# First self attention of a decoder: where the bias products of a unit's second item stand in the order of TensorE

## The edit

The four bias products of an item move into a function. They are issued right ahead of the item's own scores for items 0, 2 and 3; those of item 1 are issued behind those of item 0, ahead of the wait for the copies of the maxima and of item 0's scores. The waits for the banks go with the bias products. Nothing is computed otherwise.

```diff
+            def place_bias(p, s, n):
+
+                if n >= 3:
+                    pe.wait_ge(exp_done, n - 2)
+                table = k.U[:, 2 * p + s, 0:S]
+                for c in range(4):
+                    both = bass.AP(tensor=table.tensor, offset=table.offset + 224 - 32 * c,
+                                   ap=[table.ap[0], [-128, QT], [1, S]])
+                    nc.tensor.matmul(SCORE[n % 3][32 * c:32 * (c + 1), :], k.FLIP[:, :], both, start=True, stop=False,
+                                     skip_group_check=True)
+
             def scores(u, i):
                 n, s = 4 * u + i, i % 2
                 b, p = batch_of(2 * u + i // 2)
                 if bias and b == 0 and s == 0:
                     front.wait_for_tables(pe, p)
-                if n >= 3:
+                bank = SCORE[n % 3]
+                if bias:
+                    if i != 1:
+                        place_bias(p, s, n)
+                    if i == 0:
+                        place_bias(p, 1, n + 1)
+                elif n >= 3:
                     pe.wait_ge(exp_done, n - 2)
-                bank = SCORE[n % 3]
-                for c in range(4 if bias else 0):
-                    table = k.U[:, 2 * p + s, 0:S]
-                    both = bass.AP(tensor=table.tensor, offset=table.offset + 224 - 32 * c,
-                                   ap=[table.ap[0], [-128, QT], [1, S]])
-                    nc.tensor.matmul(bank[32 * c:32 * (c + 1), :], k.FLIP[:, :], both, start=True, stop=False,
-                                     skip_group_check=True)
                 ahead = wait_for_grain(u + 2, i) if u + 2 < UNITS else None
                 if i == 0:
                     pe.wait_ge(m_rows, u + 1)
```

## What the kernel has to compute

```python
# x (8, 256, 128), 16 heads of 8
x = x + _L0_attn_ref(_layernorm(x), Wq, Wk, Wv, Wo, rel_emb)      # touched here
x = x + _L0_xattn_ref(_layernorm(x), ctx_1024, mask, ...)
x = x + _L0_ffn_ref(_layernorm(x), w_gate, w_gate_up, w_down)

def _L0_attn_ref(hidden_states, Wq, Wk, Wv, Wo, rel_emb):
    q, k, v = shape(hidden_states @ Wq.T), shape(hidden_states @ Wk.T), shape(hidden_states @ Wv.T)
    position_bias = compute_bias(rel_emb, s, s)                   # (1, 16, 256, 256)
    scores = einsum('bhqd,bhkd->bhqk', q, k) * SCALING + position_bias
    attn = softmax(scores, axis=-1)
    ctx = einsum('bhqk,bhkd->bqhd', attn, v)
    return ctx.reshape(b, s, D_MODEL) @ Wo.T
```

## Baseline

| what | before |
|---|---|
| median of 3 runs | 1254.29 us (1253.43 to 1262.91) |
| the profiled execution: own time, span | 1261.19 us, 1259.3 us |
| mean granted TensorE clock over the span | 0.929 |
| stretch 46 to 60 us: TensorE busy, granted clock | 11.94 of 14 us, 0.54 |
| stretch 100 to 120 us: TensorE, VectorE, ScalarE busy | 18.91, 16.07, 17.82 of 20 us, clock 1.00 |
| bias products in the whole kernel | 512, 46.2 to 179.4 us |

### Its profile

How to read it: one execution, slowest core, us unless ns; L and a number is a source line. 1 busy time by engine, 2 the same in 40 slices (tenths; PEclk the granted TensorE clock), 3 DMA queues, 4 the chain that set the end, 5 groups by cost and what they waited for, 6 DMA issues and landing times. The chain is left out here.

```text
span 1259.3 us, 32719 instructions
## 1 busy us (share of the span) xinstructions
PE 1061.4 (84%) x11548; PEld 571.8 (45%) x11548; DVE 987.4 (78%) x2786; ACT 858.6 (68%) x1759; POOL 407.2 (32%) x838
## 2 busy tenths in 40 slices
PE   5899984799999999999999999996678879349993
PEld 2444433244444444444444444443334436338882
DVE  7577855688889888898888988993779967766664
ACT  3488862187888878888788887885379955325553
POOL 4222113223050230512305133002533425636661
PEclk8799997699999999999999999999879989669997
DMA  7932215613324133231332303100462031201113
GB/s 192 206 76 60 48 42 131 164 48 90 81 52 114 34 92 79 60 106 34 96 75 67 99 8 98 48 2 8 116 137 69 14 113 50 84 13 45 48 47 115
DMA packets 90178, 96.35 MB, mean 77 GB/s; under 512 B 18569, under 2 KB 76337, under 8 KB 90018
## 3 DMA queue, kind: packets, MB, share of 16 engines
q1 hardware_dynamic: 85922, 87.96, 28.0%
q0 software_dynamic: 2496, 5.12, 1.5%
q10 hardware_dynamic: 1600, 1.18, 0.3%
HBM read 67.62 MB, written 27.82 MB: 76 GB/s over the span
## 5 line engine op out<-in xcount | busy, mean ns | idle before, releaser
L1606 DVE TENSOR_REDUCE MG<-bank 128x1 f32<-128x401 f32 (+1 forms) x1024 | 515.4, 566 | 71.1 <-PE bank L1385 69.5
L1525 ACT ACTIVATE PT<-bank 128x512 f32<-128x512 f32 (+1 forms) x624 | 334.4, 598 | 52.5 <-PE bank L1403 52.0
L1403 PE MATMUL bank<-QP,KP 54*128 54x256 bf16 (+1 forms) x1664 | 253.0, 273 | 10.8 <-ACT PT L1525 1.4
L1385 PE MATMUL bank<-KP,QP 54*128 54x401 bf16 (+1 forms) x1024 | 236.2, 343 | 11.5 <-DMA KP<-ctx_k_parts 6.6
L1423 PE MATMUL bank<-PT,VP 128*9 128x256 f32 (+1 forms) x2688 | 197.2, 366 | 0.8 <-ACT XT L1525 0.8
L1696 POOL TENSOR_TENSOR MP<-MN,ZERO 128x4 bf16<-128x4 f32 x128 | 26.6, 208 | 417.8 <-DVE MN L1613 412.8
L1403 PEld LDWEIGHTS bank<-QP,KP 54*128 54x128 bf16 (+1 forms) x1664 | 111.6, 96 | 100.8 <-ACT PT L1525 24.3
L1385 PEld LDWEIGHTS bank<-KP,QP 54*128 54x128 bf16 x1024 | 75.5, 94 | 121.6 <-DVE MG L1606 97.9
L1525 ACT ACTIVATE XT<-bank 128x512 f32<-128x512 f32 (+1 forms) x208 | 117.1, 599 | 19.6 <-PE bank L1403 19.3
L1030 PE MATMUL bank<-QP,KP 51*128 51x256 bf16 x512 | 96.4, 281 | 22.1 <-ACT QP L959 8.8
L1423 PEld LDWEIGHTS bank<-PT,VP 128*9 128x9 f32 (+1 forms) x2688 | 76.1, 90 | 57.8 <-issue 20.8
(11 more groups left out here) (287 smaller groups left out, 1850.8 us busy)
## 6 DMA issues: line engine op xcount, KB each, us to landing
KP<-ctx_k_parts SPq DMA_DIRECT2D x128, 100.1 KB
ctx_k_parts<-KPARTS SPq DMA_DIRECT2D x16, 600.4 KB
KP<-ctx_k_parts SPq DMA_DIRECT2D x128, 50.0 KB
CN<-in_ctx SPq DMA_DIRECT2D x8, 768.0 KB
RAW<-in_w_gate_up SPq DMA_DIRECT2D x8, 512.0 KB, 3.7
QP<-q_parts SPq DMA_DIRECT2D x20, 192.0 KB
ctx_k_parts<-KPARTS SPq DMA_DIRECT2D x16, 200.1 KB
UQ<-bias_table SPq DMA_DIRECT2D x4, 768.0 KB, 6.4
```

What stands on the lines that cost most here:

```text
L1385: nc.tensor.matmul(GRAIN[n % NG][:, 0:w], k.QP[half, p, b * S + 128 * qt:b * S + 128 * (qt + 1)], k.KP[half, p, a:a + w], start=True, stop ...
L1403: return nc.tensor.matmul(bank[0:rows[t], S * at:S * (at + 1)], k.KP[half, p, 128 * t:128 * t + rows[t]], k.QP[half, p, b * S:(b + 1) * S] ...
L1525: nc.scalar.activation(PT[n % NP][0:rows[t], :], bank_of("s", g, t)[0:rows[t], :], ACT.Exp).then_inc(exp_done, 1)
L1606: nc.vector.tensor_reduce(MG[:, g % 4, 2 * s + qt, chunk:chunk + 1], GRAIN[n % NG][:, 0:w], AX.X, ALU.max).then_inc(m_read, 1)
```

## Forecast, written ahead of the run

The prediction took the loop through TensorE and ScalarE to bound the first attention, ScalarE's idle time capping the gain: 29 units x 0.35 us = 10.2 us, 1254.3 - 10.2 = 1244 us, range 1240 to 1251.

## On the chip

Run time went down by 0.98%.

| what | before | after |
|---|---|---|
| median | 1257.55 us (7 runs, 1253.43 to 1262.91) | 1248.94 us (7 runs, 1244.92 to 1250.47) |
| ratio to before, 95% interval | | 0.9902, 0.9879 to 0.9925 |
| profiled execution: span | 1259.3 us | 1244.4 us |

The ratio is worth 12.3 us (9.4 to 15.2 by its interval); the medians of the seven runs listed differ by less, 8.6 us. The two profiled executions differ by 14.9 us; here is where that arises. First the timelines of ScalarE and TensorE in the kernel before: the first copy of the maxima, the last copy of the values' output (the first attention's end), and the first transposes of the context, the stage that follows.

The account below looks back on a forecast made before the run.

Parts of the forecast that it names:

- the loop, not TensorE's work, held the unit: First self attention: each 4.03 us unit loops through TensorE, waiting for the maxima copies, and ScalarE, waiting for the transposes.
- the place ahead of the wait is what counts: Second item's four bias products, moved ahead of the copies' wait, let second scores and transposes come up to 0.4 us sooner.
- the group is cheap there: Ahead of TensorE's wait for the copies, a second bias group fits roughly into the gap, its bank already free.
- the idle gap: TensorE's 0.27 us idle until 113.02, between the first bias group (112.25 to 112.74) and the first scores.
- ScalarE caps the gain: Once copies follow the exponentials at once, only ScalarE's 0.39 us idle a unit has gone; 11.7 us over 60 to 180 us.
- The wait of the third item's bias products: They wait a little for the previous unit's last exponential, so the gain was taken as 0.35 us a unit.
- 29 units at 0.35 us: First self attention, 60 to 180 us: 29 units each gain 0.35 us, 10.2 us in all.
- almost nothing before 60 us: Units before 60 us, where TensorE runs at half clock, were said to give almost nothing.
- The end of the stage: The last two units of the first self attention were said to give almost nothing.
- The way to slower: Shifted order keeps TensorE at low clock longer: eight units at 1.7 us more, ending at 1258 us; slower by over 1%: 0.08.

## Looking back

### Why the prediction was right

The main cause of the gain: the second item's bias products left the loop of copies, scores and transposes that held a unit, and went into the time in which TensorE waited for the copies. That shortened a unit from 4.03 to 3.60 us and the first attention from 136.3 to 123.8 us; the kernel's ratio was 0.9902, that is 12.3 us of 1257.55 (9.4 to 15.2), and the medians fell by 8.6, to 1248.94. The forecast of 1244 us took 10.2 off 1254.3, the median of three runs; off the median of seven it would have been 1247.3.

- **That the loop, not TensorE's work, held the unit**: shown. With only the copies of the maxima cut in half, the kernel before fell from 4.03 to 3.69 us a unit, so TensorE had 0.34 us to spare.
- **That the place ahead of the wait is what counts**: shown for most of it. With the two groups in the same order but the wait between them, a unit took 3.88 us; with the group ahead of the wait but away from the first item's, 3.74. Ahead and apart therefore gains 0.29 us, adjacent but behind 0.15, both together 0.43.
- **That the group is cheap there**: right, but the prediction named only the idle gap. The second reason is that TensorE changes its form less often. Its weight loads show it; the kernel before, with the group alone between scores:

```profile
113.34 0.10 PEld L1021 LDWEIGHTS bank<-U,FLIP 96*32 96x32 bf16 x4 [0.21 <-issue]
113.67 0.09 PEld L1030 LDWEIGHTS bank<-QP,KP 51*128 51x128 bf16 x1 [0.23 <-issue]
```

and the kernel after, with both groups behind the values:

```profile
108.70 0.42 PEld L1017 LDWEIGHTS bank<-U,FLIP 96*32 96x32 bf16 x8
```

  A group alone between scores has 0.21 us of nothing ahead of its loads and 0.23 us behind; between two adjacent groups there is none. With short copies on both sides, where TensorE is the limit, this is worth 0.22 us a unit (3.69 against 3.47). The Trainium skill, page "TensorEngine Tiling (Array Packing)", section "Tiling Modes", says that a change of tiling mode, not just of tile, drains the engine; the gaps fit that, at about 0.2 us for each change.
- **That ScalarE caps the gain**: not shown. The prediction held that the gain ends with ScalarE's 0.39 us of idle time ahead of the copies. After the change no row of ScalarE in a unit shows idle time, but the loop over both engines is just as long: 1.16 us of copies, 0.15 to the first scores, 1.85 to the transposes, 0.44 to the next copies, together 3.60. Only the 1.85 changed; it was 2.28, and these 0.43 us are the gain. They are what the second item's scores come sooner, 0.42 us (0.65 to 0.23 behind the first's). With the copies shortened the unit went on to 3.47 us, but that shortens ScalarE's work and the loop alike, so which of the two holds 3.60 us stays open. As a bound, 0.39 was a little low: the two exponentials ahead of the copies now take 1.11 us instead of 1.16 to 1.18. The wait of the third item's bias products, for which the prediction went down to 0.35, did not show: from the first scores to these products it is 0.54 us, with the copies shortened as well, where the exponential that they wait for ends earlier.
- **The term that was mis-sized: 29 units at 0.35 us, and almost nothing before 60 us.** Of the units counted at full clock, 21 gained, 0.43 us each, some 9.2 us in all. The six that also turn a batch's values gained 0.15 us together: they wait for TensorE, and there the batch's values now come 0.27 us later behind the transposes, by the kernel's waits because VectorE has not yet read the bank that they take. The start of the stage, held to give almost nothing without a reason, gave 2.8 us: 1.3 in two units at half clock, which went from 5.75 to 5.09 us, and the rest in the two that follow, as the granted clock was full some 3.5 us sooner. The end of the stage, behind the last copies of the maxima, gave the remaining 0.4. That 12.5 us came out near 10.2 is in part luck: the units that gained nothing and the start that gained nearly cancel.
- **The way to slower**, a longer time at the low clock, did not come; the clock rose sooner. Worked out from the granted clock of stretches of 2 us, the rise came 11.0 us behind the stage's first copy in the changed kernel, 11.7 with the group ahead of the wait but apart and 11.4 with the change and short copies; it came at 14.3 in the kernel before, 14.5 with the group behind the wait and 14.1 in the kernel before with short copies. So the place ahead of the wait goes with the sooner rise in all six profiles. Why is open: TensorE was busy without a gap in the stretches on either side of the rise in the kernels before and after, and in the first 11 us of the stage TensorE was busy for 9.80 us in the kernel before with short copies and for 9.58 us in the changed one, whose clock rose sooner all the same.

### What to carry to other kernels

Look for the loop that passes through two engines and for where each waits for the other; an independent piece of work in the stretch that the loop must cross is worth its whole length if it can go into the wait, as long as its buffer is free by then: put still further ahead, the same group found its bank in use, and the unit took 3.74 us instead of 3.60. Put it beside work of the same form on TensorE, which here made the second group cost 0.2 us less. Then count the units that really run in that loop: those with extra work, and those at another clock, have another limit and another gain.

### What was not expected of the hardware

A group of four bias products alone between scores pushes the next scores back by 0.42 us (0.65 against 0.23 us from one item's scores to the next), and its weight loads have gaps of 0.21 us ahead and 0.23 us behind, which the profile calls "issue". And the granted clock was full at about 57.4 instead of 60.9 us with the bias products ahead of the wait; the three kernels that have them there rose 11.0 to 11.7 us into the stage, the three that have not 14.1 to 14.5.
